# Tensor-scalar compares, separate flag loads and a split first layer in the edge-judging stage of a graph network

## The edit

Four things change, all in `judge_edges`. The one-hot tiles of a step (8 by 384 elements a partition) come from eight tensor-scalar compares against a per-partition number instead of one tensor-tensor compare. `keep` and `neg` are loaded by separate calls with a semaphore each: `keep` waits for the scan that held its buffer, `neg` for the maximum scan, and the maximum scan itself waits for `neg`. The first layer waits for the transposed source rows only ahead of its last third. The send, which stood behind the whole pick, stands between its second and third lane, and what it waits for is awaited ahead of the second lane.

```diff
-                await_count(sp, held, freed)
-                await_count(sp, topped, freed)
-                first = it * RING * CHUNK + 2 * b * CHUNK
-                for flags, kept in ((keep, D.keep), (neg, D.neg)):
...
+            def load_keep(it, b):
+                load_flags(it, b, keep, D.keep, held, kept_loaded)
+
+            def load_neg(it, b):
+                load_flags(it, b, neg, D.neg, topped, neg_loaded)
...
                 if u % 2 == 0:
-                    load_flags(it, u // 2)
+                    load_keep(it, u // 2)
+                if u % 2 and not (isinstance(it, int) and it * RING + u < 3):
+                    load_neg(*((it, 0) if u == 3 else (it - 1, 1)))
...
-                pe.wait_ge(src_turned, here + 1)
                 for part, feat in ((2, attr_feat), (1, dst_feat), (0, src_feat)):
+                    if part == 0:
+                        pe.wait_ge(src_turned, here + 1)
...
                 for lane in range(PICKED_LANES):
-                    if lane == PICKED_LANES - 1:
-                        between()
+                    if lane == 1:
+                        ready()
+                    if lane == 2:
+                        send_one()
...
-                dve.wait_ge(flagged[u // 2], it * 32 + 32)
+                dve.wait_ge(kept_loaded[u // 2], it * 16 + 16)
...
-                many = PICKED_LANES * P // 2
-                nc.vector.tensor_tensor(low_hot[:, u % 2].rearrange("p k (e t) -> p k e t", t=2),
-                                        low_row[:, u].rearrange("p (e t) -> p e t", t=2).unsqueeze(1).to_broadcast([P, LOW, many, 2]),
-                                        low_id[:].unsqueeze(2).to_broadcast([P, LOW, many, 2]), ALU.is_equal).then_inc(hotted, 1)
+                for k in range(LOW):
+                    last = nc.vector.tensor_scalar(low_hot[:, u % 2, k, :], low_row[:, u], S.node_id[:, k:k + 1], None, ALU.is_equal)
+                last.then_inc(hotted, 1)
...
                 dve.wait_ge(sent, here + 1)
+                dve.wait_ge(neg_loaded[u // 2], it * 16 + 16)
```

More of the change, by code:

```diff
@@ L1559, in judge_edges @@
     FIRST_PICKED = RING
-    KEY_STEPS, KEY_PARTS = 10, 6
+    KEY_STEPS, KEY_PARTS = 9, 6
     STEPS = -(-QUARTER // CHUNK)
@@ L1588, in judge_edges @@
     low_rows = sb("low_rows", [KEY_COLS, KEY_PARTS * P], f16)
-    low_id = sb("low_id", [P, LOW, 2], f16)
     low_row = sb("low_row", [P, RING, PICKED_LANES * P], f16)
@@ L1605, in judge_edges @@
     loaded = [sem(f"judge_edges{u}_loaded") for u in range(RING)]
-    flagged = [sem(f"judge_flags{b}_loaded") for b in range(2)]
+    kept_loaded = [sem(f"judge_keep{b}_loaded") for b in range(2)]
+    neg_loaded = [sem(f"judge_neg{b}_loaded") for b in range(2)]
     src_turned, edges_turned, spaced, held = (sem(f"judge_{what}") for what in (
@@ L1745, in load_row, with load_flags @@
                 sp.dma_start(low_row[:, slot], of_pair).then_inc(loaded[u], 16)
-            def load_flags(it, b):
+            def load_flags(it, b, tile, of_edges, used, signal):
                 freed = awaited(sp, it * RING + (2 * b + 2 - RING))
                 sp.wait_ge(begun, 1)
-                await_count(sp, held, freed)
-                await_count(sp, topped, freed)
-                first = it * RING * CHUNK + 2 * b * CHUNK
-                for flags, kept in ((keep, D.keep), (neg, D.neg)):
-                    of_each = kept[stretch(first, (GROUPS - 1) * QUARTER + 2 * CHUNK)]
-                    of_each = bass.AP(of_each.tensor, of_each.offset, [[QUARTER, GROUPS], [0, FEAT], [1, 2 * CHUNK]])
-                    sp.dma_start(flags[:, 2 * b:2 * b + 2].rearrange("p s c -> p (s c)"), of_each).then_inc(flagged[b], 16)
+                await_count(sp, used, freed)
+                of_each = of_edges[stretch(it * RING * CHUNK + 2 * b * CHUNK, (GROUPS - 1) * QUARTER + 2 * CHUNK)]
+                of_each = bass.AP(of_each.tensor, of_each.offset, [[QUARTER, GROUPS], [0, FEAT], [1, 2 * CHUNK]])
+                sp.dma_start(tile[:, 2 * b:2 * b + 2].rearrange("p s c -> p (s c)"), of_each).then_inc(signal[b], 16)
+            def load_keep(it, b):
+                load_flags(it, b, keep, D.keep, held, kept_loaded)
+            def load_neg(it, b):
+                load_flags(it, b, neg, D.neg, topped, neg_loaded)
             def one(it, u):
@@ L1770, in _ @@
             over_steps(sp, one)
+            load_neg(TURNS - 1, 1)
         @block.tensor
@@ L1795, in send, with pick @@
                 last.then_inc(sent, 1)
-            def pick(it, u, between):
+            def pick(it, u, ready, send_one):
                 j = it * RING + u
@@ L1816, in one @@
                 lift(it, u)
+                send_one = (lambda: send(*before(it, u, 1))) if sends else (lambda: None)
                 if is_picked(*ahead(it, u, 2)):
-                    pick(*ahead(it, u, 2), between=ready)
+                    pick(*ahead(it, u, 2), ready=ready, send_one=send_one)
                 else:
                     ready()
-                if sends:
-                    send(*before(it, u, 1))
+                    send_one()
             pe.wait_ge(keyed, 2)
@@ L1908, in _ @@
             link(nc.vector.tensor_copy(src_high[:], src_high_i[:].rearrange("p k l -> p (k l)")))
-            link(nc.vector.tensor_copy(low_id[:], S.node_id[:, 0:LOW].unsqueeze(2).to_broadcast([P, LOW, 2])))
             x_part = [S.split[:, :, c, :] for c in range(SPLITS)]
```

## What the kernel has to compute

```python
e_feat = jnp.concatenate([x[src], x[dst], edge_attr], axis=-1)   # 400,000 x 96
h = jax.nn.relu(e_feat @ W1 + b1)                                # 64 hidden
v = h @ W2 + b2                                                  # 32 features
x_cand = jax.ops.segment_max(v, dst, num_segments=num_nodes)
return jnp.maximum(x_cand, x)
```

## Baseline

| what | value |
|---|---|
| time, median of 3 runs | 11,665.94 us (11,652.18 to 11,671.17) |
| profiled execution | 11,637.21 us, its span 11,635.2 us |
| busy share of the span: PE, DVE, ACT, POOL | 80%, 72%, 44%, 62% |
| gathers of the stage, first to last start | 6,228.2 to 9,697.2 us |
| PE, DVE, POOL busy between 7,000 and 9,000 us | 1,849.65, 1,257.00, 1,550.81 us |
| idle of DVE before the scan with `keep`, up to the `neg` load | 678.2 us in all |
| the send's multiplies in one step | 1.06 us |

### Profiler output for the unedited kernel

The page is one execution under the profiler, slowest core; times in us unless marked ns, Lnnn a source line. Parts: engine busy times, 40 slices in busy tenths (PEclk is TensorE's granted clock), DMA queues, the critical chain, the costliest instruction groups (busy, mean ns, idle before and its releaser), DMA issues. The chain is left out here.

```text
span 11635.2 us, 296734 instructions
## 1 busy us (share of the span) xinstructions
PE 9339.7 (80%) x116348; PEld 7314.3 (63%) x116348; DVE 8396.3 (72%) x10166; ACT 5081.8 (44%) x9306; POOL 7155.9 (62%) x6749
## 2 busy tenths in 40 slices
PE   3666666666666655999996999999999993999999
PEld 3555655565556545999994444444444441999998
DVE  5777777777777766878785666666666665787878
ACT  2555555555555544666662111111111110666666
POOL 6777777777777762313277777777777776131313
PEclk8555555555555557999998999999999996999999
DMA  6333333333333336999994222222222221999998
GB/s 111 101 106 108 108 108 109 107 110 104 110 106 110 110 87 229 367 352 365 347 359 141 78 79 76 76 78 79 76 75 78 78 77 55 364 348 352 348 351 319
DMA packets 952476, 1961.25 MB, mean 169 GB/s; under 512 B 311655, under 2 KB 550205, under 8 KB 951989
## 3 DMA queue, kind: packets, MB, share of 16 engines
q1 hardware_dynamic: 591353, 1680.11, 39.2%
q0 software_dynamic: 217344, 176.00, 8.4%
q10 hardware_dynamic: 143676, 103.81, 2.9%
HBM read 1581.02 MB, written 381.53 MB: 169 GB/s over the span
## 5 line engine op out<-in xcount | busy, mean ns | idle before, releaser
L208 POOL DMA_INDIRECT edge_rows<-table,edge_list x3136 | 2989.8, 953 | 1038.4 <-issue 995.5
L1700 POOL DMA_INDIRECT judge_edges_src_rows<-table,judge_ring x2560 | 2690.1, 1051 | 780.1 <-issue 778.9
L759 PE MATMUL attend_and_count_counts<-attend_and_count_hot_hi,attend_and_count_hot_lo 128*128 128x98 bf16 x15680 | 1568.5, 279 | 1103.4 <-DVE attend_and_count_hot_lo L786 773.0
L1542 POOL DMA_INDIRECT x_sb<-slot_sums,last_slot x588 | 929.3, 1580 | 2413.1 <-DMA slot_sums<-propagate_norm_whole 1244.7
L1809 PE MATMUL judge_edges_p_pick<-split,judge_edges_low_hot 128*128 128x384 bf16 (+1 forms) x13824 | 2327.1, 330 | 7.3 <-DVE judge_edges_src_rows L1867 4.4
L759 PEld LDWEIGHTS attend_and_count_counts<-attend_and_count_hot_hi,attend_and_count_hot_lo 128*128 128x128 bf16 x15680 | 1204.9, 132 | 1469.1 <-issue 743.6
L1809 PEld LDWEIGHTS judge_edges_p_pick<-split,judge_edges_low_hot 128*128 128x128 bf16 x13824 | 1337.2, 98 | 1095.4 <-issue 124.6
L886 ACT CAST attend_and_count_stage<-attend_and_count_counts 128x392 uint8<-128x392 f32 x3920 | 1567.5, 517 | 158.7 <-PE attend_and_count_counts L759 158.4
L786 DVE TENSOR_TENSOR attend_and_count_hot_hi<-attend_and_count_p_ramp,attend_and_count_key_hi 128x3136 bf16<-128x3136 bf16 x490 | 872.3, 1780 | 855.3 <-ACT attend_and_count_key_lo L855 855.0
L1278 PE MATMUL propagate_norm_p_dense<-split,propagate_norm_part 128*128 128x96 bf16 x24304 | 1098.1, 207 | 214.4 <-ACT propagate_norm_part L1170 190.8
L1278 PE MATMUL propagate_mean_p_dense<-split,propagate_mean_part 128*128 128x96 bf16 x24304 | 1090.5, 207 | 213.2 <-ACT propagate_mean_part L1170 192.6
(11 more groups left out here) (300 smaller groups left out, 14002.8 us busy)
## 6 DMA issues: line engine op xcount, KB each, us to landing
propagate_mean_raw<-matrix SPq DMA_DIRECT2D x372, 1568.0 KB
propagate_norm_raw<-matrix SPq DMA_DIRECT2D x372, 1568.0 KB
matrix<-attend_and_count_stage SPq DMA_DIRECT2D x245, 784.0 KB
scan<-attend_and_count_out SPq DMA_DIRECT2D x196, 272.0 KB
edge_rows<-table,edge_list POOLq DMA_INDIRECT x3136
inject<-attend_and_count_zeros SPq DMA_DIRECT2D x49, 1024.0 KB
judge_edges_dst_rows<-inject SPq DMA_DIRECT2D x195, 256.0 KB
judge_edges_attr_rows<-in_edge_attr_dram SPq DMA_DIRECT2D x195, 256.0 KB
```

What stands on the lines that cost most here:

```text
L208: nc.gpsimd.indirect_dma_start(out=S.edge_rows[:, u, g, j, :], out_offset=None, in_=D.table0[:, :], in_offset=rows_of(S.edge_list[:, u, g, ...
L759: last = nc.tensor.matmul(counts[:, bank, NH * k:NH * k + NH], hot_lo[:, u, slot, :], hot_hi[:, u, slot, :], start=True, stop=True)
L1542: nc.gpsimd.indirect_dma_start(out=S.x[:, h, :], out_offset=None, in_=D.slot_sums[0:j * BLOCK, :], in_offset=rows_of(S.last_slot[:, h:h + ...
L1700: nc.gpsimd.indirect_dma_start(out=src_rows[:, u, lane, :], out_offset=None, in_=D.table2[:, :], in_offset=rows_of(ring[:, u, lane:lane + ...
```

## Measured

Faster: a run takes 1.6% less time than it did.

The changed kernel takes 11,479.47 us, median of 4 runs (11,474.37 to 11,483.83), against 11,662.92 us for the kernel before (median of 4): a ratio of 0.9843, 95% interval 0.9826 to 0.9860, or 183 us less. The forecast was 11,543 us with 11,480 as its lower end.

A forecast was written before the change was run, and what follows sets the result against it. The prediction took GpSimd's gathers to bound the edge-judging stage. 192 steps times 0.64 us less hold-up, 123 us, off 11,665.9 gave about 11,543 us, 8 times in 10 between 11,480 and 11,635.

The forecast's parts named there:

- That GpSimd bounds the stage: Edge-judging stage: GpSimd's 2,560 gathers start over 3,469 us, 17.6 us a step, with only issue time idle between them.
- The term that was mis-sized: Gathers held up by the compare in edge judging: 0.9 us a step before, about 0.25 us with eight short compares.
- That the wait for the flags lies off the path: Held-destination scan in edge judging: VectorE idles long in its flag wait, but this was put at no effect on time.
- That the early start of the first layer lies off the path: First layer in edge judging: starting it early was claimed to lie off the path, like the flag wait.
- The second limit: Pick to pick, 15.8 us plus about 1 us of second-layer tiles: 16.8 us, not binding, capping the gain at 160 us.
- The rival that every one of the eight compares holds up a gather afresh: Edge-judging compares: 0.18 us each, 1.4 us a step instead of 0.9, 96 us more, 11,762 us; slower given 0.05.

## Review

### Why the prediction was wrong in its size and right in its direction

The main cause: in the kernel before, GpSimd issues indirect gathers (DMAs that fetch 128 source rows each, 13 a step) without a pause in the edge-judging stage. The large compare on VectorE, one tensor-tensor instruction of 3,072 elements a partition, held up those that started during it, 1.02 us in each of 192 steps of 17.6 us. The eight short compares hold them 0.06 us a step. The gathers' span fell by 176 us, from 3,469 to 3,293, at the same median gather of 0.944 us, and the whole time by 183 us, to 11,479 us. About 60 of the 183 us also needed the separate flag loads.

- **That GpSimd bounds the stage** was right. With the large compare put back into the changed kernel the whole gain went, and 53 us beyond it (ratio 1.0042 to the kernel before).
- **The term that was mis-sized** is the hold-up of gathers by the compare. The prediction took 0.9 us a step before and 0.25 us after, from a few gathers of two steps and one of another stage. Counted over some 170 steps it was 1.02 and 0.06. The scan that spreads the destinations' rows, also on VectorE, gave 0.06 us of that back (0.36 before, 0.42 after), so 0.90 us a step went where 0.64 was forecast: 173 us in place of 123. That alone would put the sum at about 11,493 us, inside the forecast range; the measured 11,479.47 lies half a microsecond below its lower end of 11,480. The gathers' span accounts for 176 of the 183 us, and no run says where the other 7 lie; the stages ahead, which the change does not touch, differ by 18 us between the two profiled executions. In the changed kernel the loop named below sets the step. With the compares and flag loads alone, where the gathers themselves bind, they were held 0.11 us by the compares and 0.47 by the scan, still less than the 0.75 forecast for both.
- **That the wait for the flags lies off the path** was true of the kernel before only. (The scan waits for the `keep` and `neg` flags, which were loaded together.) With the compares alone, and the joint flag load kept, the kernel gained 108 us (0.9910) and the step stuck at 17.00 us; with the separate loads as well, and nothing else, it reached 0.9855. So about 60 of the 183 us need the flag loads. The sum booked the whole gain to the compares, and put at nothing a wait that becomes the limit as soon as the gathers are faster.
- **That the early start of the first layer lies off the path** holds: without it, and with the second layer behind the pick, 0.9855 (0.9839 to 0.9872) against 0.9843 (0.9826 to 0.9860) with everything.
- **The second limit** is the loop of TensorE's pick and VectorE's `select`: the pick has one PSUM tile, and `select` frees it. With the second layer's multiplies inside, it was put at 16.8 us a step, a cap of 160 us on the gain, and said not to bind, since the gathers were forecast at 17.0. It measured 16.68 us from pick to pick, and it does bind: `select` waited for the pick 189 times in 3,200 us, and in each of 186 steps the source rows were turned 1.47 us or more before they were wanted. The gathers' span shrank by 176 us, more than that cap. With the second layer put back behind the pick the loop opened in half of the steps, but the gathers themselves then needed 16.80 us. So the move cost nothing and gained nothing that was measured.
- **The rival that every one of the eight compares holds up a gather afresh** by 0.18 us fell: 107 gathers were held in some 180 steps, by 0.10 us each. Eight short tensor-tensor compares did as well (11,475 us), so it is the length of the single instruction and not its form that counted. That a long tensor-scalar compare also holds a gather was seen (1.45 us in place of 0.94), but in that kernel the loop of pick and `select` set the step, so what it would cost by itself stays open.

The Trainium skill ("SBUF — State Buffer", Who interferes with whom) states that a VectorE instruction with two inputs in SBUF contends with a GpSimd instruction that reads SBUF. The Trainium skill ("SBUF — State Buffer", Summary: rules for kernel authors) states that of two such instructions the second one to issue is blocked until the first finishes. The trace agrees where the gather came second: all 169 gathers that started inside the two-input compare ended about 0.82 us behind its end, and the scan with two SBUF inputs held 140 of 180, while the maximum scan, one of whose inputs lies in PSUM, held none of the gathers that started inside it. Where the gather came first, the trace shows neither of the two blocked: 114 of the 115 gathers under way when the compare began took their usual 0.94 us, and the compare took 1.70 to 1.75 us throughout. The Trainium skill ("SBUF — State Buffer", Who interferes with whom) says that a probe showed tensor-tensor instructions not to stall a DMA issued by GpSimd; here the measurement decides, and these indirect gathers were held 1.02 us a step by one.

### What to carry to other kernels

Where GpSimd issues DMAs without a pause, take its mean less its median instruction, times the count, as the price of hold-ups, and look for the VectorE instruction inside which the long ones start: it can be cut into short ones even if that costs VectorE time it has idle. Before booking the gain, find the next loop and its length: here the flag load (17.0 us) and the loop of pick and select (16.7 us) stood close behind the gathers (17.6 us), and the first would have kept a good third. Where another loop sets the step, the hold-ups seem to adjust to fill it, and their sum no longer tells what they cost: three kernels that were held by different instructions, 0.47 to 0.49 us a step, all took 16.7 us.

### What the runs showed of the hardware

- With the flag loads separated and the large compare kept (the other two parts of the change in place as well) the kernel was 53 us slower: the steady distance of 3.57 us from compare to scan let a gather meet the scan in every step (0.57 us a step against 0.36).
- Eight tensor-scalar compares of 384 elements took a median of 2.05 us together, one of 3,072 elements 0.98 us; eight tensor-tensor compares took a median of 2.20 us together, against 1.72 us for the one of 3,072. Cutting thus cost VectorE up to 1.1 us a step, which it had idle.
- A gather that starts inside a two-input VectorE instruction ends about 0.8 us behind it (0.82 for the large compare, 0.75 for the scan), so nearly all of its work is still to do. One that is under way when the large compare begins is not held (114 of 115). One that was under way when the long tensor-scalar compare began was held near its end, in 188 of 190 cases, and ended 0.12 or 0.13 us behind it.
